# One pipeline over both batches in a two-layer cross-attention, with F32R score products on half rows, two PSUM banks for maxima and two pairs for scores

### What does this kernel compute?

```python
# layer 0: three softmaxes over 16 keys each
q = heads(x @ w_q, 8)
z = 0.5 * attend(q, anat @ w_k, anat @ w_v) + 0.5 * attend(q, dis @ w_k_dis, dis @ w_v_dis) + attend(q, delta @ w_k_dis, delta @ w_v_dis)
x = z @ w_out + b_out + x
# layer 1: one softmax over 1024 keys
q, k, v = x @ Wq, ctx @ Wk, ctx @ Wv            # 20 heads of 16
scores = einsum('bhqd,bhkd->bhqk', q, k) / 4
probs = softmax(scores, axis=-1)
x = einsum('bhqk,bhkd->bhqd', probs, v) @ Wo + bo + x
```

### What does the change do?

Almost every function is rewritten. What it does:

- Layer 0 and the first projections are done for batch 0 alone. The maxima of the first group start then. Everything of batch 1 (its layer 0, K, Q and V) and the last projection of batch 0 are units put between the steps of the attention, one a step.
- K and Q go through DRAM as two float32 parts (high and low). Three products of parts are stacked, 48 rows, for the even heads on rows 0 to 47 and for the odd heads on rows 64 to 111. Two rows of maxima (high and low) follow, for 50 rows. The products are F32R in place of bf16.
- In the steps the maxima have banks 0 and 1, the scores banks 2 to 5 in two pairs, the value product bank 6, and every other unit bank 7. The exponentials stay 1024 wide.
- The loops over groups are unrolled, and 44 maxima are made ahead in all.

```diff
-    NPAIR = [(0, 0), (0, 1), (0, 2), (1, 0), (1, 1), (2, 0)]
+    NPAIR = [(0, 0), (0, 1), (1, 0)]
     STK = len(NPAIR) * D1
+    HALF = P // 2
+    SIDES = [(0, slice(0, STK)), (HALF, slice(HALF, HALF + STK))]
-    LEAD = 12
-    MAX_BANK = [[0, 1, 0], [1, 0, 7, 1], [0, 7, 1, 0, 7], [1, 0, 7, 1], [0, 7, 1, 0], [1, 0, 1], [0, 1, 7, 0, 1], [7, 0, 1, 7]]
+    LEAD = 44
+    FIRST = [
+        [("s0", 0), ("kv0", 1)],
+        [("s0", 1), ("U", 0, 0), ("U", 0, 1), ("U", 0, 2)],
+        [("s0", 2), ("pT", 0), ("cT", 0), ("cT", 1)],
+        [("s0", 3), ("pT", 1), ("x1", 0), ("cT", 2), ("cT", 3)],
+        [("pT", 2), ("x1", 1), ("x1T", 0), ("k", 0, 0, 0)],
+        [("pT", 3), ("x1", 2), ("x1T", 1), ("k", 0, 0, 1)],
+        [("x1", 3), ("x1T", 2)],
+        [("x1T", 3), ("q", 0, 0)],
+    ]
+    WHILE_LOADING = ([("U", 1, k) for k in range(3)] + [("xT", 1, c) for c in range(3)] + [("cT", v) for v in range(4, 8)]
+                     + [("k", 0, 1, 0), ("k", 0, 1, 1)])
+    AFTER_PAIR = {0: ("k", 0, 2, 0), 1: ("k", 0, 2, 1), 2: ("q", 0, 1), 4: ("q", 0, 2), 15: ("neg", 0)}
+    AFTER_PAIR.update({n: ("v", 0, t) for t, n in enumerate((5, 7, 8, 10, 11, 13, 14, 16))})
+    S0_AT = {6: 4, 8: 5, 10: 6, 12: 7}
+    X1_AT = {10: 4, 12: 5, 14: 6, 16: 7}
+    XA = {NKT * g + 5: ("neg", g + 1) for g in range(NG - 1)}
+    XB = {NKT * (g + 1): ("turn", g) for g in range(NG - 1)}
+    XB.update({1 + c: ("q0", 1, c) for c in range(3)})
+    XA.update({9: ("pT", 4), 11: ("pT", 5), 15: ("pT", 7), 12: ("x1T", 4), 14: ("x1T", 5), 16: ("x1T", 6), 18: ("x1T", 7)})
+    XA.update({17: ("k", 1, 0, 0), 19: ("k", 1, 0, 1), 20: ("q", 1, 0), 33: ("k", 1, 1, 0), 34: ("k", 1, 1, 1), 35: ("q", 1, 1),
+               36: ("k", 1, 2, 0), 38: ("k", 1, 2, 1), 39: ("q", 1, 2)})
+    XA.update({step: ("v", 1, t) for t, step in enumerate((22, 23, 25, 26, 27, 28, 30, 31))})
+    XA.update({44: ("ft", 0), 46: ("fin", 0), 47: ("ft", 1), 49: ("fin", 1), 50: ("ft", 2), 52: ("fin", 2), 54: ("ft", 3), 56: ("fin", 3)})
+    def ring():
+        for n in range(36):
+            yield n % 5
+        n = 0
+        while True:
+            yield n % 2
+            n += 1
...
+            def max_scores(n):
+                g, u = n // UNITS, n % UNITS
+                pair, qt, half, rows = u // (4 * TB), u // 4 % TB, u // 2 % 2, SIDES[1 - u % 2][1]
+                if u == 0:
+                    pe.wait_ge(stack_in[g % BUF], (g // BUF + 1) * LOAD)
+                bank = free_bank(("m", n))
+                pe.matmul(ps[:, bank, :], QS[rows, g % BUF, pair, qt * P:(qt + 1) * P], KS[rows, g % BUF, pair, half * 512:half * 512 + 512],
                           start=True, stop=True).then_inc(max_mm, 1)
+            def scores(m):
+                g, kt, h = m // (GH * NKT), m // GH % NKT, m % GH
+                r0 = SIDES[h % 2][0]
+                rows = slice(r0, r0 + STK + 2)
+                if kt == 0 and h == 0:
+                    pe.wait_ge(m_in, (g + 1) * 32)
+                bank = free_bank(("s", m))
+                pe.matmul(ps[:, bank, :], KS[rows, g % BUF, h // 2, kt * P:(kt + 1) * P], QS[rows, g % BUF, h // 2, :],
+                          start=True, stop=True).then_inc(s_mm, 1)
...
+            for n in range(LEAD // 2):
+                max_scores(2 * n)
+                max_scores(2 * n + 1)
+                if n in AFTER_PAIR:
+                    unit(AFTER_PAIR[n])
...
+            for t in range(STEPS):
+                for p in range(PAIRS):
+                    n, m = LEAD + 4 * t + 2 * p, GH * (t + 1) + 2 * p
+                    if n < NM:
+                        max_scores(n)
+                    if t + 1 < STEPS:
+                        scores(m)
+                        scores(m + 1)
+                    if n < NM:
+                        max_scores(n + 1)
+                    if p == 0:
+                        if t in XA:
+                            unit(XA[t])
+                        values(t)
+                        if t in S0_AT:
+                            unit(("s0", S0_AT[t]))
+                        if t in X1_AT:
+                            unit(("x1", X1_AT[t]))
+                    elif t in XB:
+                        unit(XB[t])
```

More of the change, by code:

```diff
@@ L57, in two_layer_cross_attention @@
[L57 to L67, removed]
+    LEAD = 44
+    NM = NG * UNITS
+    STEPS = NG * NKT
@@ new lines, in two_layer_cross_attention, with placed @@
+    XA.update({step: ("v", 1, t) for t, step in enumerate((22, 23, 25, 26, 27, 28, 30, 31))})
+    XA.update({44: ("ft", 0), 46: ("fin", 0), 47: ("ft", 1), 49: ("fin", 1), 50: ("ft", 2), 52: ("fin", 2), 54: ("ft", 3), 56: ("fin", 3)})
+    EXP0_AT = {7: 4, 9: 5, 11: 6, 13: 7}
+    SUM0_AT = {8: 4, 10: 5, 12: 6, 14: 7}
+    X1B_AT = {13: 4, 15: 5, 17: 6, 19: 7}
+    WO1_AT = 41
+    bank_of, before, last_in = {}, {}, {}
+    def placed(u, bank):
+        bank_of[u], before[u] = bank, last_in.get(bank)
+        last_in[bank] = u
@@ new lines, in ring, with place_all @@
+    def ring():
[5 more added lines that the diff above has]
+            n += 1
+    def place_all():
+        m_ring = ring()
+        for c in range(3):
+            placed(("xT", 0, c), c)
+        placed(("tok",), 3)
+        placed(("kv0", 0), 7)
+        for c in range(3):
+            placed(("q0", 0, c), 4 + c)
+        x_at = 0
+        for u in [u for step in FIRST for u in step] + WHILE_LOADING:
+            if u[0] == "s0":
+                placed(u, u[1] % 2)
+            elif u[0] in ("kv0", "pT", "x1", "x1T"):
+                placed(u, {"kv0": 3, "pT": 2, "x1": 3, "x1T": 4}[u[0]])
+            else:
+                placed(u, 5 + x_at % 3)
+                x_at += 1
+        for n in range(LEAD // 2):
+            placed(("m", 2 * n), next(m_ring))
+            placed(("m", 2 * n + 1), next(m_ring))
+            if n in AFTER_PAIR:
+                placed(AFTER_PAIR[n], 5 + x_at % 3)
+                x_at += 1
+            if n in S_AFTER:
+                for side in range(2):
+                    h = 2 * S_AFTER[n] + side
+                    placed(("s", h), 2 + h)
+        for t in range(STEPS):
+            for p in range(PAIRS):
+                n = LEAD + 4 * t + 2 * p
+                if n < NM:
+                    placed(("m", n), next(m_ring))
+                for side in range(2):
+                    m = 4 * (t + 1) + 2 * p + side
+                    if m < 4 * STEPS:
+                        placed(("s", m), 2 + m % GH)
+                if n < NM:
+                    placed(("m", n + 1), next(m_ring))
+                if p == 0:
+                    if t in XA:
+                        placed(XA[t], 7)
+                    if t % NKT == 0:
+                        placed(("pv", t // NKT), 6)
+                    for what, at in (("s0", S0_AT), ("x1", X1_AT)):
+                        if t in at:
+                            placed((what, at[t]), next(m_ring))
+                elif t in XB:
+                    placed(XB[t], 7)
+        placed(("turn", NG - 1), 7)
+        for t in range(TB, NT):
+            placed(("ft", t), t % 2)
+            placed(("fin", t), 2 + t % 2)
@@ L69, in two_layer_cross_attention @@
+    place_all()
+    order = [u for u in bank_of if u[0] in "kqv"]
+    proj_no = {u: f for f, u in enumerate(order)}
+    split_no = {u: k for k, u in enumerate(u for u in order if u[0] != "v")}
+    k_parts = nc.dram_tensor("k_parts", [2, B * DM, SK], F32, kind="Internal").ap()
+    q_parts = nc.dram_tensor("q_parts", [2, B * DM, SQ], F32, kind="Internal").ap()
     with ExitStack() as ctx:
@@ new lines, in _ @@
+            store(("k", 0, 0, 1))
+            load_k(0)
+            store(("q", 0, 0))
+            load_q(0)
+            load_k(1)
+            load_q(1)
+            for u in (("k", 0, 1, 0), ("k", 0, 1, 1), ("k", 0, 2, 0), ("k", 0, 2, 1), ("q", 0, 1)):
+                store(u)
+            load_k(2)
+            load_q(2)
+            store(("q", 0, 2))
+            max_rows(0)
+            for t in range(STEPS):
+                g, kt = t // NKT, t % NKT
+                u = XA.get(t - 1, ("",))
+                if u[0] in ("k", "q"):
+                    store(u)
+                elif u[0] == "fin":
+                    store_out(u[1])
+                if t == NKT:
+                    sp.wait_ge(q0_mm, 2 * 3)
+                    load_weight(sp, wo1, w_o1, P, wo1_in)
+                if kt == 6 and g + 1 < NG:
+                    max_rows(g + 1)
+                if kt == 7 and g + BUF < NG:
+                    load_k(g + BUF)
+                    load_q(g + BUF)
@@ L346, in _ @@
+            for t in range(TB, NT):
+                store_out(t)
             sp.wait_ge(out_done, 16 * NT)
@@ new lines, in _, with stage_v @@
+            normalise0(2)
+            normalise0(3)
+            for t in range(3):
+                add_bias1(t)
+            pool.wait_ge(w_high, 3 * WQ1 + 3)
+            pool.wait_ge(w_low, 2 * WQ1 + 2)
+            pool.wait_ge(v0bd_made, 3)
```

(265 more changed lines are left out.)

1112 lines of the change are left out of this document (393 added, 719 removed).

### What does the profiler show before the change?

The page is one execution under the profiler, slowest core; times in us unless marked ns, Lnnn a source line. Parts: engine busy times, 40 slices in busy tenths (PEclk is TensorE's granted clock), DMA queues, the critical chain, the costliest instruction groups (busy, mean ns, idle before and its releaser), DMA issues.

```text
span 388.4 us, 6618 instructions
## 1 busy us (share of the span) xinstructions
PE 365.0 (94%) x1952; PEld 164.1 (42%) x1952; DVE 266.4 (69%) x481; ACT 232.2 (60%) x331; POOL 73.2 (19%) x113
## 2 busy tenths in 40 slices
PE   3899889889899889999999999999999999989977
PEld 2578667656445443333323333333333323323435
DVE  1383165763599929888898888988888898841134
ACT  3483245525344256776767776686776767687841
POOL 4235024644343230100101001000100101000000
PEclk9997799999899999999999999999999999999999
DMA  8930012168252224080621607035080520000011
GB/s 253 301 99 1 0 40 84 61 114 171 81 163 83 63 54 71 3 121 3 90 34 39 85 1 122 0 61 61 1 122 0 91 32 1 0 1 2 34 35 68
DMA packets 23145, 25.70 MB, mean 66 GB/s; under 512 B 2782, under 2 KB 19286, under 8 KB 23126
## 3 DMA queue, kind: packets, MB, share of 16 engines
q1 hardware_dynamic: 19797, 22.50, 28.5%
q10 hardware_dynamic: 3328, 2.97, 2.8%
HBM read 18.12 MB, written 7.21 MB: 65 GB/s over the span
## 4 chain that ended last, share of the span: by engine, by line
PE 86%; DVE 6%; ACT 3%; issue 2%; DMA 2%; POOL 0%; ACTq 0%; DVEq 0%
PE ps L845 23%; PE ps L1026 19%; PE ps L945 19%; PE ps L1018 17%; DVE mx L713 2%; PE ps L973 2%; DMA xs<-in_x_dram 1%; PE ps L1041 1%; PE ps L883 1%; ACT probs L586 1%; PE ps L857 1%; DVE rest L706 1%; PE ps L1009 1%; PE ps L982 1%; PE ps L1057 1%
## 5 line engine op out<-in xcount | busy, mean ns | idle before, releaser
L713 DVE TENSOR_REDUCE mx<-ps 128x1 f32<-128x512 f32 x320 | 199.7, 682 | 26.8 <-PE ps L945 25.5
L586 ACT ACTIVATE probs<-ps 128x1024 f32<-128x1024 f32 x142 | 137.5, 1022 | 53.1 <-PE ps L1018 53.1
L945 PE MATMUL ps<-KS,QS 96*128 96x512 bf16 x320 | 106.4, 384 | 2.2 <-DVE mx L713 2.1
L1018 PE MATMUL ps<-QS,KS 99*128 99x512 bf16 x320 | 91.2, 379 | 2.0 <-ACT V L539 0.7
L1026 PE MATMUL ps<-probs,VS 128*32 128x512 f32 x640 | 85.8, 604 | 0.1
L945 PEld LDWEIGHTS ps<-KS,QS 96*128 96x128 bf16 x320 | 25.0, 96 | 89.7 <-DVE mx L713 71.5
L1018 PEld LDWEIGHTS ps<-QS,KS 99*128 99x128 bf16 x320 | 30.4, 98 | 40.5 <-ACT probs L586 5.3
L402 POOL TENSOR_TENSOR parts<-rest,parts 128x512 bf16<-128x512 f32 (+1 forms) x18 | 20.8, 1156 | 29.5 <-ACT parts L530 29.5
L1026 PEld LDWEIGHTS ps<-probs,VS 128*32 128x32 f32 x640 | 13.1, 108 | 25.4 <-issue 25.0
L629 ACT ACTIVATE probs<-ps 128x1024 f32<-128x1024 f32 x18 | 17.4, 1021 | 9.9 <-PE ps L1018 9.9
L430 POOL TENSOR_TENSOR neg_p<-neg,one 128x16 bf16<-128x16 f32 x10 | 2.2, 222 | 96.8 <-DVE neg L719 96.8
(11 more groups left out here) (139 smaller groups left out, 410.9 us busy)
## 6 DMA issues: line engine op xcount, KB each, us to landing
KS<-k_parts SPq DMA_DIRECT2D x60, 128.0 KB, 4.2
QS<-q_parts SPq DMA_DIRECT2D x60, 64.0 KB, 4.5
k_parts<-parts SPq DMA_DIRECT2D x8, 384.0 KB, 2.5
cs<-in_ctx_dram ACTq DMA_DIRECT2D x2, 768.0 KB, 15.6
q_parts<-parts SPq DMA_DIRECT2D x4, 384.0 KB, 3.4
xs<-in_x_dram SPq DMA_DIRECT2D x2, 640.0 KB, 6.6
out_dram<-xs SPq DMA_DIRECT2D x8, 160.0 KB, 1.8
k_parts<-parts SPq DMA_DIRECT2D x4, 192.0 KB, 2.8
```

Of the source, the lines that this page charges most:

```text
L586: act.activation(probs[:, (2 * kt + p) % 4, :, :], ps[:, 2 + 2 * p:4 + 2 * p, :], ACT.Exp, scale=float(D1) ** -0.5).then_inc(exp_done, 1)
L713: dve.tensor_reduce(mx[:, j, u:u + 1], ps[:, bank, :], AX.X, ALU.max).then_inc(max_done, 1)
L945: pe.matmul(ps[:, bank, :], QS[0:STK, j, h, qt * P:(qt + 1) * P], KS[0:STK, j, h, half * 512:half * 512 + 512], start=True, stop=True).the ...
L1018: m = pe.matmul(ps[:, 2 + h, :], KS[0:STK + 3, j, h, kt * P:(kt + 1) * P], QS[0:STK + 3, j, h, :], start=True, stop=True)
```

### How fast was the old version?

| what | value |
|---|---|
| time, median of 3 runs | 388.98 us (388.57 to 391.05) |
| the profiled execution's own time | 390.17 us |
| its span | 388.4 us |
| busy: TensorE, VectorE, ScalarE, GpSimd | 365.0, 266.4, 232.2, 73.2 us |
| granted TensorE clock, mean | 0.982 |
| VectorE maxima, 128x512, x320 | 199.7 us busy, mean 682 ns |
| ScalarE exponentials, 128x1024, x160 | mean 1022 and 1021 ns |
| chain of waits, shares of TensorE's lines | projections and other chained products (L845) 23%, value products (L1026) 19%, maxima (L945) 19%, scores (L1018) 17% |

### What was expected?

The prediction took a loop of TensorE and VectorE through two maxima banks as the bound: 105 us front, 69 steps at 3.05 (210), 45 exposed batch 1 work, 28 for 11 steps, 16 for last tiles: 404 us, between 368 and 430.

### What happened to the run time?

The changed kernel took 508.97 us (median of 10 executions) against 390.19 us for the kernel before beside it; the ratio is 1.29, with a 95% interval of 1.283 to 1.299. The time goes with the granted TensorE clock, which differs from one execution to the next: 491.9 us at a mean clock of 0.889 (in an execution outside the ten), and 515.6 us at 0.821. The ratio rests on the faster executions. The profiled one took 514.09 us.

A forecast was written before the change was run, and what follows sets the result against it.

The forecast's parts named there:

- The front: Before the steps: maxima start after batch 0 alone, at about 72 us, 44 done at about 105, some 40 us off.
- The loop: In the attention steps: two banks for maxima make TensorE's refills and value product alternate with VectorE, 3.05 us a step.
- 45 of 55 exposed: Batch 1's work between maxima: about 55 us of TensorE, of which 45 us lengthen the steps.
- The halves side by side: Maxima and score products on alternate row halves run in parallel, TensorE's step below 2.5 us; if not, over 420 us.
- The rival: In the steps: VectorE's order hides the loop, 276 maxima at 0.63 set the pace; about 358 us; faster had 0.30.
- The last 11 steps: Attention steps without maxima: 28 us, from two exponentials at 1.94 plus waits for scores and values.
- The last tiles: End of the kernel, after the steps: 16 us.

### Why was the prediction wrong?

The prediction said 404 us (368 to 430), slower likelier than not. The side was right; the loss was 119 us in place of 14.

**What caused the outcome.** The largest part is the work of batch 1 and the other units that the change puts between TensorE's maxima and value products. With the products of maxima and scores put on full rows (0 to 111 or 113, the full-row kernel), which brings the clock to 0.964, the span is 472.3 us, and the first 69 steps, those with maxima, take 314.8 us where 69 steps without units would take 235 (69 x 3.41): 79.5 us. About 9 of them are units that every group needs, batch 1 or not (about 1 us in eight steps). Leaving out layer 0 of batch 1 and all but the first product of its projections took that kernel from 481.9 to 425.9 us. The other two parts are of like size. One is TensorE's clock: 512.3 us of span at 0.81 became 472.3 at 0.964, 40 us, or 27 by the medians, and since full rows make a step 0.12 us longer, the clock alone was worth some 8 us more. The other is the loop through two banks: 3.29 us a step at the full clock against 2.84 for most steps before, about 31 us in the 69 steps. Against these stand the 25 us by which the steps start earlier.

**Where the 404 us went.** The profiled span of 512.3 us is 108 over the forecast: 14 at the front, 17 in the loop (69 x 0.24), 34.5 in the work between the steps (79.5 in place of 45), 35 for the clock in these steps (they took 341.1 us, less 69 x 3.29 and 79.5), and 8 at the end. Six of the 14 and the 8 are the clock too, as the full-row kernel doesn't have them. So in this execution the clock, some 48 us, is the largest miss; in the one at 0.889, which took 22 us less, it is no larger than the work between the steps.

**The front: right, then too short.** Maxima were to start at about 72 us, and did at 75.4. Their first 44 were to be done at 105, and the first value product came at 119.1. From 108 to 124 us TensorE ran at half clock, which the forecast didn't have; with full rows it was 113.5. So the steps started 25 us earlier than before in place of some 40.

**The loop: right mechanism, wrong size.** The prediction had VectorE and the value product take turns because only two banks hold maxima, 3.05 us a step (its four terms add up to 3.02). It is 3.29. The mechanism was shown by giving the maxima a third bank where one was free: 2.84 us a step, with 0.36 us of idle VectorE in place of 0.71. The missing part lies between the engines. A bank is free at 452.40, and the next maximum's product starts at 452.45; 0.42 later comes the value product, 0.99 later the next maximum's product, 0.54 later VectorE's first maximum, and two maxima take 1.29. The 0.3 us from a free bank to the value product was 0.47, and the 0.4 from the next product to VectorE was 0.54.

**What batch 1 costs in the steps: the term that was badly sized.** The sum had 55 us of TensorE work with 45 exposed. The full-row kernel has 79.5 us over the 69 steps. The step that failed is "45 of 55 exposed", which counted TensorE's own time only and took part of it for hidden. In these 69 steps TensorE is busy for 292.0 of 314.7 us; in a step without units it is for 3.33 of 3.41. By these numbers, an estimate, 62 us of the 79.5 are TensorE's own work on units, none of it hidden, and 17 are waits. The waits come from what a unit brings to the other engines. Layer-0 scores and outputs take the maxima's two banks, and with them come two VectorE instructions of 0.56 us ahead of the next maximum, and in one such step TensorE waited 2.50 us for GpSimd's negated maxima. Such steps took up to 9.0 us in place of 3.41. Before, that work was in a front of its own, where it overlapped with projections.

**The clock: a step the prediction did not have.** It took 2.4 GHz for granted from the clock of 1.00 in the steps before. In the changed kernel the clock halves for stretches of up to 24 us, and a step without units is then 4.76 us in place of 3.29. The waits of TensorE alone are not the reason: a kernel with the same durations and order as the full-row one, but with all products of maxima and scores on rows 0 to 49, had TensorE busy 91% of the span and a clock of 0.77 (565.7 us), against 88% and 0.96 (481.9 us) with 112 to 114 rows. In this kernel, then, the few rows in use are what costs the clock. By the Trainium skill's page "TensorE: Matmul & The Clock Gate", section "What's actually happening", the clock is set by how busy the array has recently been, between two levels. The two levels agree with these traces. The busy share on the page of the profile does not order these two kernels rightly; the rows in use do. What starts a fall is open in part. The clock fell at about 348 us, after a stretch in which ScalarE and VectorE split a weight between two maxima and TensorE stood idle for 1.79 us in one wait, as these rows of the changed kernel show.

```profile
340.00:344.00 4.00, 3.46 (x24) 1.23 (x25) 2.85 (x6) 3.11 (x6) 0.28 (x1) 1.00 0.68 135
344.00:348.00 4.00, 2.05 (x12) 0.52 (x11) 3.13 (x6) 2.31 (x4) 0.34 (x1) 1.00 0.00 0
348.00:352.00 4.00, 3.97 (x16) 1.28 (x16) 1.94 (x3) 1.57 (x2) 0.00 (x0) 0.56 0.00 0
352.00:356.00 4.00, 3.64 (x19) 1.43 (x15) 2.58 (x4) 2.55 (x4) 0.00 (x0) 0.50 0.00 0
```

TensorE was busy for 2.05 of 4.00 us, then the clock went to 0.50 and stayed there although it was busy for 3.97 and 3.64. The full-row kernel has the same wait (1.90 us), and its clock fell there as well:

```profile
320.00:324.00 4.00, 2.00 (x9) 1.06 (x6) 3.55 (x6) 2.12 (x3) 0.00 (x0) 0.95 0.00 0
324.00:328.00 4.00, 4.00 (x15) 1.61 (x15) 1.81 (x4) 1.38 (x2) 0.00 (x0) 0.62 0.00 0
328.00:332.00 4.00, 3.92 (x22) 1.86 (x20) 2.92 (x5) 2.46 (x4) 0.00 (x0) 1.00 0.00 0
```

But it was back after 3.4 us (323.6 to 327.0), and in the changed kernel only after 13.6 (348.5 to 362.1). With all products on rows 0 to 49 the same 1.90 us wait was followed by 17.0 us at half clock; with full rows and little of batch 1 it was followed by no fall. So the wait alone doesn't settle it: after it the clock stayed low for 0 to 3.4 us on full rows and for 13.6 to 17.0 on few. What decides at which wait it falls stays open.

**The halves side by side: right, and worth little.** They were to bring TensorE's own step below 2.5 us without shortening the loop. A maximum's and a score's product start together, and four products start within 0.35 us (450.57 to 450.92), where on full rows it takes 0.81 (389.92 to 390.73). TensorE's own step by itself shows in no run. The Trainium skill's "TensorEngine Tiling (Array Packing)", section "Key Properties", says that different tiles can load weights and multiply in parallel, and the trace agrees: both products of a pair start within 0.01 us. At the full clock the step is 3.29 us with halves and 3.41 with full rows, since waits for VectorE take up most of what was saved.

**The rival.** The way to 358 us had VectorE's own order hide the loop, with maxima back to back. It did not come about: VectorE was idle for 125 us before its maxima in the changed kernel, behind TensorE's products. Its terms (98, 276 x 0.63, 30, 28 and 16) also add up to 346 and not to 358.

**The end.** The last 11 steps were forecast at 28 us and took 33.0 (first to last value product), at a clock partly halved; with full rows they took 29.0. The last tiles took 19 us in place of 16, and 15 with full rows.

### What carries over to other kernels?

Before work is moved from a serial front into a tight pipeline, count for each piece what every engine does in it, in the order in which the pipeline's loop meets them, and not the work of the bounding engine alone: here 45 us became 80. Look, too, at which banks the moved work takes. Count banks as the distance between two engines; with two, a 1.06 us product between refills held a reducer that needs 2.5 us a step to 3.29. And when products shrink to part of the rows, look at the granted clock before counting the time saved: it can halve even with TensorE busy.

### What did the runs show of the hardware?

- The granted clock followed the rows in use, not the busy share: 0.77 with 48 to 50 rows and TensorE 91% busy, 0.96 with 112 to 114 rows and 88% busy, in kernels that are alike otherwise.
- At the full clock a product of 48 rows by 512 columns took as long as one of 112 rows (0.50 us first in line, about 0.23 us from start to start). Here fewer rows saved time only by running two at once.
- One wait of 1.8 to 1.9 us in the same place was followed by half the clock for 3.4 us or not at all with 112 to 114 rows, and for 13.6 and 17.0 us with 48 to 50.
- The time of one kernel moved by 22 us with the clock (491.9 us at 0.889, 514.1 at 0.81), about 3 us for each 0.01; the kernel before did the same in a narrower range (388.7 us at 0.987, 402.0 at 0.944). Small differences in such a kernel are only readable step by step, at the same clock.
